# Order of VectorE and GpSimd work in attention, stage ends without drain, expert-major keys, and second-set loads on SyncE

### Which function is being tuned?

```python
h = patch_embedding_and_layernorm(x)                    # 64 x 197 x 192
h = h + attention(layernorm(h))                         # 12 heads, rotary, causal
n = layernorm(h)
# first set: every token goes to the expert of its largest probability
common = expert_mix(n, route_c) * scale_c
# a token whose rank by probability among the tokens of its expert is over
# the capacity (12608 / 4 = 3152) counts as dropped
dropped = rank(pmax_c within route_c) >= capacity
# second set: only dropped tokens keep its result
unique = expert_mix(n, route_u) * scale_u
out = h + common + dropped * unique
# one expert: gelu(n @ W1 + b1) @ W2 + b2, 192 -> 768 -> 192
```

### What does the change do?

In attention, VectorE takes the low part of the turned image (`n1_lo`) ahead of the first statistics (`stats1`) instead of behind them, the normalisation ahead of the second statistics, and the last row maximum behind the low parts of q and k. GpSimd splits a weight chunk one step later and near the head of its step, and waits for the embedding sum ahead of its last causal mask. The semaphores of attention are no longer cleared in a block of their own but by SyncE in turn 8 of `common`; those of `common` aren't cleared; blocks end without GpSimd's drain. `keys` and what is compared with it are laid out expert by expert. In `common`, a row load waits for the result of an earlier tile, and no longer for its scatter. In `unique`, SyncE issues all loads, behind its index load, and ScalarE takes over the copy into the high part from VectorE.

```diff
-                    n1_lo(i(2))
+                    stats1(i(1))
                     row_max(i(4), 1)
                     rope(i(2), 0)
                     rope(i(2), 1)
                     patches_lo(i(0))
                     row_max(i(4), 2)
+                    normalise(i(6))
                     stats2(i(1))
-                    normalise(i(6))
-                    row_max(i(4), 3)
                     att_lo(i(6))
                     qk_lo(i(2), 0)
                     qk_lo(i(2), 1)
+                    row_max(i(4), 3)
...
                     sum_rows(i(0), 1)
-                    stats1(i(0))
+                    n1_lo(i(1))
...
                     root(i(1), 0, norm1)
                     causal(i(6), 3)
+                    chunk_lo_part(Step(s.n - 1))
                     affine(i(1))
...
                     sort_turn(s.n, 1)
-                    chunk_lo_part(s)
+                    if s.n < IMAGES:
+                        pool.wait_ge(emb_sum[1], s.n + 1)
                     causal(i(5), 2)
...
-            turn_of.append(max(ready_step(batch_of(j)) + 1, before + (1 if before < IMAGES else j % 2)))
+            turn_of.append(max(ready_step(batch_of(j)) + 1, before + (1 if before < IMAGES + 2 else j % 2)))
...
-        with nc.Block() as block:
+        with nc.Block(no_gpsimd_drain=True) as block:
...
-        clear(nc, used)
-def clear(nc, used):
-    with nc.Block() as block:
-        @block.sync
-        def _(sp):
-            for s in used:
-                sp.sem_clear(s)
+        return used
...
+                    if k == CLEAR_AT:
+                        for s in used:
+                            sp.sem_clear(s)
...
-                    landed(sp, out_done, n - DEEP, 32)
+                    since(sp, ydone, n - DEEP + 1)
...
-                        if PLACE_FROM + t * (TILES_C + 1 - PLACE_FROM) // SCATTERS == k:
+                        if PLACE_FROM + t * (TILES_C - 2 - PLACE_FROM) // SCATTERS == k:
...
-        plan = dict(keys=sb("keys", [T, NT, EXPERTS]), hot_u=sb("hot_u", [T, NT, EXPERTS]),
+        plan = dict(keys=sb("keys", [T, EXPERTS, NT]), hot_u=sb("hot_u", [T, EXPERTS, NT]),
...
-                    link(dve.tensor_tensor(found[:].rearrange("p e t -> p t e"), keys[:], per_expert(cand), ALU.is_ge))
+                    link(dve.tensor_tensor(found[:], keys[:], per_expert(cand), ALU.is_ge))
...
                 def body(tile):          # unique, SyncE
                     indices(tile(0))
+                    weights1(tile(1))    # waits for layer 1 of tile(3)
+                    weights2(tile(1))    # waits for layer 2 of tile(3)
+                    biases(tile(1))      # waits for the result of tile(3)
...
                 def body(tile):          # unique, ScalarE
-                    weights1(tile(1))
                     x_hi(tile(1))
                     gelus(tile(2))
-                    weights2(tile(1))
-                    biases(tile(1))
...
                         ins.then_inc(gelu, 1)
+                        if k == 0:
+                            since(act, l2, tile, 1, -1)
+                        f = slice(2 * k, 2 * k + 2)
+                        since(act, gelu, tile, 3, k + 1)
+                        act.copy(act_p[0][tile.p][:, f, :], act_f[tile.p][:, f, :]).then_inc(ahi, 1)
...
-                        since(dve, gelu, tile, 3, k + 1)
                         f = slice(2 * k, 2 * k + 2)
-                        dve.tensor_copy(act_p[0][p][:, f, :], act_f[p][:, f, :]).then_inc(ahi, 1)
                         since(dve, ahi, tile, 3, k + 1)
...
-                    for n in range(2):
-                        ins = dve.tensor_tensor(ysum[:, n, :], l2_bank[n][:, 1, :], b2b[p][:], ALU.add)
-                    ins.then_inc(ysummed, 1)
+                    dve.tensor_tensor(ysum[:], l2_banks[:, :, 1, :], b2b[p][:], ALU.add).then_inc(ysummed, 1)
```

More of the change, by code:

```diff
@@ L73 @@
 SETS_C = 3
+CLEAR_AT = 8
 WC = 2 * C
@@ L207, in program @@
                                                                          ("sum", F32), ("jump", F32))])
-        attention(nc, sb, sem, psum, x, w_emb, tok_rows, pos, gamma, beta, w_qk, w_v, w_proj, w_router, b_router,
+        used = attention(nc, sb, sem, psum, x, w_emb, tok_rows, pos, gamma, beta, w_qk, w_v, w_proj, w_router, b_router,
                   turns, tri, ident, w_experts, lower, valid, identity, expert_in, sorted_rows, w_parts, plan)
-        common(nc, sb, sem, psum, identity, plan, sorted_rows, unique_list, w_parts, b1, b2, out)
+        common(nc, sb, sem, psum, identity, plan, used, sorted_rows, unique_list, w_parts, b1, b2, out)
         unique(nc, sb, sem, psum, identity, plan["tables"][:, COLUMNS:2 * COLUMNS], unique_list, expert_in, w_parts,
@@ L1169, in batch_piece @@
                                           hot[:, :, :, 0:EXPERTS], ok, ALU.mult).then_inc(mask_ready, 1)
-                        dve.tensor_tensor(plan["hot_u"][:, g:g + n, :].rearrange("p (b t) e -> p b t e", t=2),
+                        dve.tensor_tensor(plan["hot_u"][:, :, g:g + n].rearrange("p e (b t) -> p b t e", t=2),
                                           hot[:, :, :, EXPERTS:ALL_E], ok, ALU.mult)
                     if piece == 4:
-                        k = plan["keys"][:, g:g + n, :]
+                        k = plan["keys"][:, :, g:g + n].rearrange("p e g -> p g e")
                         dve.wait_ge(mask_ready, b + 1)
@@ L1430, in table_flags, with common @@
     link(dve.tensor_scalar(table[:, 3 * TABLE + 1:3 * TABLE + 2], rows_i[:, 0:1], 1, None, ALU.arith_shift_right))
-def common(nc, sb, sem, psum, identity, plan, sorted_rows, unique_list, w_parts, b1, b2, out):
+def common(nc, sb, sem, psum, identity, plan, used, sorted_rows, unique_list, w_parts, b1, b2, out):
     table = plan["tables"][:, 0:COLUMNS]
@@ L1439, in common @@
     with ExitStack() as own:
-        used = []
         out_done, placed = [sem(f"c_out_done{i}") for i in range(2)], sem("c_placed")
+        stage_sem = sem
         def sem(name):
-            used.append(own.enter_context(nc.semaphore("c_" + name)))
-            return used[-1]
+            return stage_sem("c_" + name)
         def buf(name, shape, dt=F32):
@@ L1463, in common @@
         idx_out = two("idx_out", [128, 2], U32)
-        above, work = buf("above", [T, NT, EXPERTS]), buf("work", [T, NT, EXPERTS])
+        above, work = buf("above", [T, EXPERTS, NT]), buf("work", [T, EXPERTS, NT])
         found = buf("found", [T, EXPERTS, NT], BF16)
-        mask16 = buf("mask16", [T, NT, EXPERTS], BF16)
+        mask16 = buf("mask16", [T, EXPERTS, NT], BF16)
         tot, incl = buf("tot", [T, EXPERTS, NT]), buf("incl", [T, EXPERTS, NT])
-        pre = buf("pre", [T, NT, EXPERTS])
+        pre = buf("pre", [T, EXPERTS, NT])
         left, dropped, place = buf("left", [T, NT]), buf("dropped", [T, NT]), buf("place", [T, NT])
@@ L1617, in _ @@
                     pool.wait_ge(out_done[i], 32 * ((TILES_C + 1 - i) // 2))
-                pool.drain()
             @block.tensor
@@ L1686, in prefix @@
                     pe.wait_ge(mask_ready, n + 1)
-                    m = mask16[:].rearrange("p t e -> p (t e)")
+                    m = mask16[:].rearrange("p e t -> p (e t)")
                     pe.matmul(bank_pre, lower[:], m, start=True, stop=True)
@@ L1788, in per_expert @@
                 def per_expert(ap):
-                    return ap[:].unsqueeze(1).to_broadcast([T, NT, EXPERTS])
+                    return ap[:].unsqueeze(2).to_broadcast([T, EXPERTS, NT])
                 def count_above(i):
@@ L1812, in scan @@
                     dve.wait_ge(prefix_done, n + 1)
-                    link(dve.tensor_copy(tot[:], bank_tot.rearrange("p (t e) -> p e t", e=EXPERTS)))
+                    link(dve.tensor_copy(tot[:], bank_tot.rearrange("p (e t) -> p e t", e=EXPERTS)))
                     for e in range(EXPERTS):
@@ L1820, in ranks @@
                     link(dve.tensor_tensor(tot[:], incl[:], tot[:], ALU.subtract))
-                    link(dve.tensor_tensor(pre[:], bank_pre.rearrange("p (t e) -> p t e", e=EXPERTS),
-                                           tot[:].rearrange("p e t -> p t e"), ALU.add))
+                    link(dve.tensor_tensor(pre[:], bank_pre.rearrange("p (e t) -> p e t", e=EXPERTS), tot[:], ALU.add))
                 def late(k):
@@ L1828, in late @@
                         with nc.allow_low_precision("a count up to 128 is exact in bfloat16"):
-                            dve.tensor_reduce(cnt16[:], above[:].rearrange("p t e -> p e t"), AX.X, ALU.add)\
+                            dve.tensor_reduce(cnt16[:], above[:], AX.X, ALU.add)\
                                 .then_inc(counted, 1)
@@ L1843, in late @@
                         link(dve.tensor_tensor(work[:], work[:], above[:], ALU.add))
-                        link(dve.tensor_reduce(left[:], work[:], AX.X, ALU.add))
```

(42 more changed lines are left out.)

### Where does the old version spend its time?

The page is one execution under the profiler, slowest core; times in us unless marked ns, Lnnn a source line. Parts: engine busy times, 40 slices in busy tenths (PEclk is TensorE's granted clock), DMA queues, the critical chain, the costliest instruction groups (busy, mean ns, idle before and its releaser), DMA issues. The chain is left out here.

```text
span 2154.4 us, 52647 instructions
## 1 busy us (share of the span) xinstructions
PE 1769.2 (82%) x17731; PEld 1589.9 (74%) x17731; DVE 1592.7 (74%) x3866; ACT 1090.0 (51%) x2208; POOL 1271.9 (59%) x1653
## 2 busy tenths in 40 slices
PE   3789999899899898998998988137699999965875
PEld 3678887778778777877787876137699999965875
DVE  3578998889888888888888874488886555643664
ACT  2256666656666666666665654023355555631322
POOL 4366777778777777777777763301225556543553
PEclk8799999999999999999999985568899999987998
DMA  2435566566656666666666542451122665417341
GB/s 74 120 110 156 156 178 179 171 180 186 182 170 181 182 179 175 181 183 173 180 182 180 166 139 86 140 197 50 49 68 86 240 237 183 153 35 260 63 121 29
DMA packets 155588, 321.04 MB, mean 149 GB/s; under 512 B 40521, under 2 KB 97330, under 8 KB 155340
## 3 DMA queue, kind: packets, MB, share of 16 engines
q1 hardware_dynamic: 122348, 259.97, 40.5%
q0 software_dynamic: 25696, 40.79, 7.2%
q10 hardware_dynamic: 7296, 17.12, 2.3%
HBM read 356.64 MB, written 124.48 MB: 223 GB/s over the span
## 5 line engine op out<-in xcount | busy, mean ns | idle before, releaser
L1059 DVE TENSOR_REDUCE s_row_max<-psum 100x4 f32<-100x800 f32 (+2 forms) x320 | 283.3, 901 | 39.4 <-PE psum L632 31.7
L880 ACT ACTIVATE s_p_k<-psum 100x800 f32<-100x800 f32 (+2 forms) x320 | 240.7, 778 | 109.7 <-PE psum L660 109.7
L1593 POOL DMA_INDIRECT out_rows<-s_c_y,s_c_idx_out x106 | 113.3, 1069 | 290.4 <-DVE s_c_y L1776 267.1
L175 PE MATMUL psum<-s_w_hi,s_n1t_hi 128*100 128x384 f32 (+1 forms) x512 | 171.4, 335 | 95.5 <-DVE s_n1t_lo L1023 95.5
L1274 POOL TENSOR_TENSOR s_rstd<-s_var_eps,s_minus_half 100x2 f32<-100x2 f32 x192 | 138.0, 719 | 186.5 <-DVE s_var_eps L1004 186.4
L175 PE MATMUL psum<-s_wemb_hi,s_x_hi 128*100 128x192 f32 x768 | 206.6, 269 | 37.3 <-DVE s_x_lo L954 34.5
L1309 POOL TENSOR_SCALAR_AFFINE_SELECT s_p_k<-s_p_k 100x400 f32<-100x400 f32 (+2 forms) x320 | 194.1, 616 | 66.9 <-ACT s_p_k L880 65.8
L177 PE MATMUL psum<-s_wemb_hi,s_x_lo 128*100 128x192 f32 x768 | 200.9, 262 | 0.0
L1727 ACT ACTIVATE s_c_act<-psum,s_c_b 128x256 f32<-128x256 f32 x318 | 132.8, 468 | 134.3 <-PE psum L1649 94.1
L176 PE MATMUL psum<-s_wemb_lo,s_x_hi 128*100 128x192 f32 x768 | 200.4, 261 | 0.0
L1665 PE MATMUL psum<-s_c_w,s_c_act_hi 128*128 128x384 f32 x636 | 188.4, 364 | 7.9 <-DVE s_c_y L1776 7.7
(11 more groups left out here) (254 smaller groups left out, 6037.5 us busy)
## 6 DMA issues: line engine op xcount, KB each, us to landing
s_c_w<-w_parts SPq DMA_DIRECT2D x53, 1536.0 KB
s_c_w<-w_parts SPq DMA_DIRECT2D x53, 1152.0 KB
s_x_in<-in_x SPq DMA_DIRECT2D x64, 600.0 KB
s_u_w<-w_parts ACTq DMA_DIRECT2D x19, 1536.0 KB
s_q_stack<-qk_dram SPq DMA_DIRECT2D x384, 75.0 KB, 2.6
s_k_stack<-qk_dram SPq DMA_DIRECT2D x384, 75.0 KB, 2.6
s_c_rows<-sorted_rows SPq DMA_DIRECT2D x53, 452.0 KB
expert_in<-s_packed SPq DMA_DIRECT2D x64, 353.1 KB
```

The costliest lines, as they stand in the source:

```text
L175: eng.matmul(out, a_hi, b_hi, start=first, stop=False)
L880: ins = act.activation(dst.rearrange("p (s a) q -> p a s q", a=2), t_banks[:, :, at0:at0 + (b - a) * n].rearrange("p a (s q) -> p a s q", ...
L1059: ins = dve.tensor_reduce(rmax[at.u % 2][:, t, 0:HEADS].rearrange("p (a s) -> p a s", a=2)[:, :, a:b], s_banks[:, :, at0:at0 + (b - a) * n ...
```

### How fast was the old version?

| what | value |
|---|---|
| time, median of 3 runs | 2154.35 us (2150.8 to 2158.24) |
| profiled execution: its time, and its span | 2156.19 us, 2154.4 us |
| PE busy | 1769.2 us (82%) |
| DVE busy | 1592.7 us (74%) |
| ACT busy | 1090.0 us (51%) |
| POOL busy | 1271.9 us (59%) |

### What was predicted before the run?

TensorE was taken as near full in attention, VectorE as fuller in the threshold-test stretch. Terms -45, -20, -8 and about zero sum to -73 us, taken down a little to 2084 us; no range, but an adverse case near 2175 us.

### Faster or slower?

Run time went down by 3.8%.

| | before | after |
|---|---|---|
| time, median | 2156.3 us (2150.8 to 2160.02, 4 runs) | 2073.43 us (2072.27 to 2077.47, 4 runs) |
| ratio to before | | 0.9621, 95% interval 0.9595 to 0.9647 |
| span of the profiled execution | 2154.4 us | 2070.5 us |
| DVE busy / PE busy | 1592.7 / 1769.2 us | 1485.3 / 1752.6 us |

A forecast was written before the change was run, and what follows sets the result against it.

The forecast's parts named there:

- The swap of the low part and the statistics gives 45 us: Attention: VectorE's swap gives TensorE its operand earlier; half of the 103 us wait over 64 steps counted, -45 us.
- the statistics come later, but GpSimd already waits for statistics there: Attention: later statistics tolerable, since GpSimd already waits and their image has most of a step until its next use.
- the other side that the prediction named: Attention's wait moves to row maximum or masks, up to 0.5 us a step lost; second set loses 2 us a tile; near 2175 us.
- The threshold tests give 8 us: Contiguous threshold tests shorten a stretch where VectorE is fuller than TensorE: -8 us, an estimate without a row.
- The block ends give 20 us: Between the stages: two clearing blocks and the drains go, -20 us; one block had held GpSimd for 12.2 us.
- The second set is about zero: Second expert set: about -15 us at the change of expert against +18 us from index fetching, together about zero.
- +18 us: Second set: SyncE waits for a tile's result before fetching indices, 10.8 us a tile, +1.2 us for some 15 tiles.
- 15 us at the change of expert: Second set: ScalarE no longer waits for results before its next tile, weights come without that detour: about -15 us.

### Why was the prediction right, and which of its steps were wrong?

The time was predicted as 2084 us; it was 2073.43 us. The sum was near by luck in good part: attention was counted at 45 us and gave 39.5, but for another reason than the forecast one; the first expert set was counted at 8 us and gave 43.7, more than five times as much; and the second set, thought to come out at about zero, lost 19.8 us. The last two errors made up for each other.

**The main cause.** The 83.9 us between the two profiled spans come from three places, less a loss in a fourth. Attention: 39.5 us, which is 67.2 us of gain from the rest of the change less a loss of 27.7 us from VectorE's new order; of the gain, GpSimd's earlier weight split is worth 24.3 us and its wait for the embedding sum 16.0 us, each undone alone in VectorE's old order (in the changed kernel's order 13.3 us and nothing), and the remaining 27 us were not taken apart. The first expert set: 43.7 us, which the layout of the keys (27.3 us slower with the old layout alone) and the row load's shorter wait (17.3 us slower with the old wait alone) account for between them. The ends of the stages: 20.5 us, read from the two traces alone. The second expert set gave back 19.8 us.

**"The swap of the low part and the statistics gives 45 us": wrong in its cause.** The prediction laid TensorE's wait for the low part, 1.6 us a step, to the first statistics that stood ahead of it on VectorE, and took half of it as the gain (half of its 103 us would be 52; the sum has 45). The wait was there, and it did become shorter, from 69.5 us in 43 steps to 38.0 us in 44. But with VectorE's whole order put back, the statistics ahead again, it was 41.0 us in 44, so most of the fall came without the swap; and with this swap alone undone the kernel took 2050.15 us, 23.3 us less than with it. The step that failed was "the statistics come later, but GpSimd already waits for statistics there". That wait was read as slack; it was the sign that the statistics were late already. Behind the low part they had to stand for ScalarE's high part as well, 41.7 us in 45 steps, and GpSimd and ScalarE waited longer for them in turn. TensorE got back 9 us of wait in those steps. This is close to the other side that the prediction named, a wait that only moves, at a loss of 0.5 us a step: the swap alone cost 26.7 us of attention's end, 0.42 us in each of 64 steps. But the wait moved to the high part and the statistics, not to the row maximum or the masks, and the gain from GpSimd's order hid it.

**What did shorten attention.** VectorE's own operations were longer before. An operation of 100x32 with both inputs in SBUF took 1.70 us in the median, and 0.19 us after; in the timeline it ended when GpSimd's weight split and the mask behind it ended. GpSimd's split now runs while VectorE works out of PSUM (in the trace after, 1.02 us from 800.87 us on, beside two rotary products from 800.34 to 802.16 us). The profile page shows only means, and the prediction took VectorE's busy time as given: from 400 to 1250 us it went from 746.3 us in 43 steps to 737.7 us in 45, 1.0 us less a step. The Trainium skill says in "SBUF — State Buffer", section "Who interferes with whom", that a VectorE instruction with two SBUF inputs contends with a GpSimd instruction that reads SBUF, and that the loser is blocked for the other's whole instruction. The trace agrees, 1.72 us against 0.19 us, and adds that the block went on over two GpSimd instructions in a row (1.01 and 0.55 us); with GpSimd's wait between the two the same operation took 1.20 us in the median. VectorE's record starts 0.16 us ahead of the split's, so the trace does not show which of the two came first. The rotary product, which reads PSUM and one SBUF input, took 0.96 us before and 0.95 us after.

How far the stretched operations make the gain can be added up from the traces, line by line against the run with VectorE's order put back. With the split late in that order VectorE's operations in attention took 25 us longer in all, and attention ended 24.3 us later. Without the wait they took 11 us longer, and it ended 16.0 us later. In the kernel before they took 38 us longer, and it ended 67.2 us later. So the lengths match the split's gain and cover the larger part of the wait's, but not the 27 us beyond. In the kernel before GpSimd's own 256 rotation sums were longer too, 0.72 us in the mean against 0.61 us, 29 us in all; what they cost no run shows. A match of sums is an argument and no proof, since length is not yet time: in the changed kernel's order the late split stretched four lines of VectorE by 71 us together, and attention ended only 13.3 us later.

**"The threshold tests give 8 us": right in kind, mis-sized.** The layout was worth 27.3 us. The prediction had the tests shorten a stretch in which VectorE is fuller than TensorE, at an estimate without a row, though the row was there: each of 26 comparisons took 2.43 us, and 0.69 us after, 45 us in all. VectorE set the pace while they ran.

**The row load was not in the sum.** The change lets a row load of the first set wait for an earlier tile's result and no longer for its scatter; the prediction put that at nothing, without a reason. But SyncE issues in order: what stood behind the row load, the next expert's biases, came late too. With the old wait alone the kernel took 2090.77 us, 17.3 us more; ScalarE's wait for biases rose from 21.7 to 36.9 us, and results at a change of expert were 15 to 17 us apart instead of 8 to 9 us.

**"The block ends give 20 us": right.** Without the clearing blocks and the drains the two gaps between stages shrank by 10.1 and 10.4 us. No run put them back, and which of the two counts was not taken apart.

**"The second set is about zero": half right.** The loop was foreseen as it came: result, index, gather, turn, two layers, result, forecast at 10.8 us a tile with +18 us; the stage became 19.8 us longer and tiles 11.45 us apart in the mean. One loop took 21.9 us, 11.1 of it from the result to the landed rows, where the prediction had counted 12. With the index loads alone moved to ScalarE the kernel took 2035.66 us, and tiles were 7.9 us apart. What failed was the gain to set against it, 15 us at the change of expert, read off as 33.5 us for that one change: the chain printed only its longest pieces, two results were left out between those at 2078.18 and 2111.65 us, and three tiles of 10.2, 12.2 and 11.1 us were read as one.

### What carries over to other kernels?

A wait on an engine that is off the critical path is not slack when what it waits for is needed by others; before two pieces of work are swapped, follow what stands behind the one that moves back. Look at the shortest and the longest time of one instruction, not at its mean alone: the operation that took 0.19 us in one place and 1.7 us in another was held by another engine, and the cure was in that engine's order. What such a hold costs is another matter: 25 us of it cost 24 us in one order of the step, and 71 us cost 13 us in the other. In a queue that issues in order, the worst wait decides for all that stands behind it, so loads that wait for a late result belong behind, or in another queue than, those that the next tile needs first.

### What did the runs show of the hardware that was not expected?

- A comparison of 100x512 took 2.43 us with its bfloat16 output written at a step of 256 bytes and its second input changing from element to element, and 0.69 us with the output in order and that input held: 3.5 times, for the same number of elements.
- A small VectorE operation held up by GpSimd was not let in between two GpSimd instructions that followed each other at once: 1.72 us, for instructions of 1.01 and 0.55 us. Where GpSimd waited 0.53 us between the two, it ended with the first: 1.21 us.
